# Attention over 9,216 positions: both row tiles of the second product on one chunk, each in a bank of its own

## What was changed

Both row tiles work on the same chunk in every step. Row tile 0 sums in bank 0 of `zbank`, row tile 1 in bank 1. VectorE adds first bank 0 and then bank 1 to `acc`, the second add waiting for the first. TensorE begins the second product of a chunk only when both adds of the chunk before are done; before, there was one add per chunk and a bank was refilled two chunks later. The lag of the second product is 10 steps for both row tiles (it was 10 and 11), that of the adds 11 (it was 12), and one step at the end falls away.

```diff
-LOW_LAG = 10
-UP_LAG = LOW_LAG + 1
+Z_LAG = 10
-ADD_LAG = UP_LAG + 1
+ADD_LAG = Z_LAG + 1
...
             if c < TAIL:
-                return zbank[:, c % 2, :]
+                return zbank[:, row, :]
...
-                low, up = NCH * t + j - LOW_LAG, NCH * t + j - UP_LAG
-                has_low, has_up = 0 <= low <= LAST, up >= 0
-                if has_low:
-                    group, at = place(low)
-                    if at in v_piece_at:
-                        pe.wait_ge(v_made, len(V_PIECES) * group + v_piece_at[at] + 1)
-                    if low >= 2 and t < TG:
-                        pe.wait_ge(added, low - 1)
...
+                c = NCH * t + j - Z_LAG
+                group, at = place(c)
+                if at in v_piece_at:
+                    pe.wait_ge(v_made, len(V_PIECES) * group + v_piece_at[at] + 1)
+                if c and t < TG:
+                    pe.wait_ge(added, c)
...
                 for b in range(G):
-                    if has_low:
-                        last = second_product(0, low, b, b == 0, low >= TAIL and b == G - 1)
-                    if has_up:
-                        if b == 0 and up < TAIL:
-                            pe.wait_ge(z_done, NCH * t + j - LOW_LAG)
-                        last = second_product(1, up, b, up >= TAIL and b == 0, b == G - 1)
+                    for row in range(2):
+                        last = second_product(row, c, b, b == 0, b == G - 1)
...
-                        act.wait_ge(z_done, NCH * t + j - SLOTS + UP_LAG - LOW_LAG + 1)
+                        act.wait_ge(z_done, NCH * t + j - SLOTS + 1)
...
-                dve.wait_ge(z_done, NCH * t + j - ADD_LAG + 2)
+                dve.wait_ge(z_done, c + 1)
                 if group == GROUPS:
                     dve.wait_ge(out_stored[at], 32)
-                if group % GROUPS == 0:
-                    ins = nc.vector.tensor_tensor(acc[:, at, :], z_place(c, 1), raw[:, at, :], ALU.add)
-                elif group % GROUPS == SWAP:
+                before = raw if group % GROUPS == 0 else acc
+                nc.vector.tensor_tensor(acc[:, at, :], z_place(c, 0), before[:, at, :], ALU.add).then_inc(low_added, 1)
+                dve.wait_ge(low_added, c + 1)
+                if group % GROUPS == SWAP:
                     ins = nc.vector.scalar_tensor_tensor(acc[:, at, :], z_place(c, 1), W_b, acc[:, at, :],
                                                          ALU.add, ALU.add)
```

More of the change, by code:

```diff
@@ L53, in attention_kernel @@
     LAST = TG * NCH - 1
-    TAIL = TG * NCH - LOW_LAG
+    TAIL = TG * NCH - Z_LAG
     assert C * 2 == P and N % CHUNK == 0 and N % GM == 0 and B == 2
@@ L305, in second_products @@
             def second_products(t, j, between):
-                low, up = NCH * t + j - LOW_LAG, NCH * t + j - UP_LAG
-                has_low, has_up = 0 <= low <= LAST, up >= 0
-                if has_low:
-                    group, at = place(low)
-                    if at in v_piece_at:
-                        pe.wait_ge(v_made, len(V_PIECES) * group + v_piece_at[at] + 1)
-                    if low >= 2 and t < TG:
-                        pe.wait_ge(added, low - 1)
[L315 to L321, removed]
-                for b in range(G):
-                    if has_low:
-                        last = second_product(0, low, b, b == 0, low >= TAIL and b == G - 1)
-                    if has_up:
-                        if b == 0 and up < TAIL:
-                            pe.wait_ge(z_done, NCH * t + j - LOW_LAG)
-                        last = second_product(1, up, b, up >= TAIL and b == 0, b == G - 1)
+                c = NCH * t + j - Z_LAG
[4 more added lines that the diff above has]
+                    pe.wait_ge(added, c)
+                if t == TG:
+                    n = c - TAIL
+                    if n < RING:
+                        held = filled[len(filled) - RING + n]
+                        pe.wait_ge(probs_made, UNITS * held[1] + held[2] + 1)
+                    else:
+                        pe.wait_ge(added, c - RING + 1)
+                for b in range(G):
+                    for row in range(2):
+                        last = second_product(row, c, b, b == 0, b == G - 1)
                     if b == G - 2:
@@ L422, in between @@
                             make_variance(1, slot("variance", 1))
-                    if NCH * t + j >= LOW_LAG:
+                    if NCH * t + j >= Z_LAG:
                         second_products(t, j, between)
@@ L429, in _ @@
             turns(turn)
-            for j in range(NCH, NCH + UP_LAG - NCH):
+            for j in range(NCH, Z_LAG):
                 second_products(TG, j, lambda: None)
@@ L524, in take_yv @@
                                         v_bias.unsqueeze(1).to_broadcast([P, G, C]), ALU.add).then_inc(yv_read, 1)
[L526 to L530, removed]
             def add_z(t, j):
@@ L625, in _ @@
             turns(turn)
-            for j in range(NCH, NCH + ADD_LAG - NCH):
+            for j in range(NCH, ADD_LAG):
                 add_z(TG, j)
```

## What the kernel has to compute

```python
def conv1x1(x, w, b):
    return jnp.einsum('bchw,oc->bohw', x, w) + b[None, :, None, None]

def block(frame, theta_w, theta_b, phi_w, phi_b, W_w, W_b):
    x = conv1x1(frame, theta_w, theta_b).reshape(B, C, N).transpose(0, 2, 1)
    y = conv1x1(frame, phi_w, phi_b).reshape(B, C, N)
    scores = jnp.einsum('bnc,bcm->bnm', x, y)
    attn = jax.nn.softmax(scores, axis=1)
    z = jnp.einsum('bnm,bmc->bnc', attn, x)
    z = z.transpose(0, 2, 1).reshape(B, C, H, W)
    return conv1x1(z, W_w, W_b)

# group norm over 32 groups of channels, then the block, then the residual
out = x + block(group_norm(x), ...)
```

## Baseline

| | before |
|---|---|
| median of 3 runs | 2288.95 us (2288.09 to 2289.5) |
| the profiled execution's own time | 2288.86 us |
| its span in the profile | 2287.1 us |
| PE busy | 2261.4 us (99%) |
| DVE busy | 1913.0 us (84%) |
| ACT busy | 1486.1 us (65%) |
| POOL busy | 238.8 us (10%) |
| share of PE in the chain that ended last | 98% |
| adds to `acc` at line 548 | 395, 692 ns each |
| maxima (line 553) | 1296, 1218 ns each |

### Profiler output for the unedited kernel

One profiled execution on the slowest core, in us unless ns is written; L12 is line 12 of the kernel. 1 busy time (PEld: TensorE's weight loads), 2 busy tenths in 40 slices (PEclk: granted clock), 3 DMA queues, 4 the chain that ended last, 5 costly groups with the idle time before them and its releaser, 6 DMA issues.

```text
span 2287.1 us, 49674 instructions
## 1 busy us (share of the span) xinstructions
PE 2261.4 (99%) x21716; PEld 1061.8 (46%) x21716; DVE 1913.0 (84%) x2173; ACT 1486.1 (65%) x2643; POOL 238.8 (10%) x195
## 2 busy tenths in 40 slices
PE   6999999999999999999999999999999999999999
PEld 2444444444444444444444444444444444444444
DVE  7888888888888888889888888888888888888886
ACT  5666666666666666666666666666666666666662
POOL 0100011000100011000100011000100011000100
PEclk9999999999999999999999999999999999999999
DMA  2000000000000000001120000000000000000001
GB/s 62 6 6 8 11 7 7 7 12 6 7 6 8 11 7 7 6 16 43 48 48 6 12 7 6 7 12 7 6 7 6 11 7 6 6 12 7 3 3 42
DMA packets 22200, 29.28 MB, mean 13 GB/s; under 512 B 4384, under 2 KB 16736, under 8 KB 21984
## 3 DMA queue, kind: packets, MB, share of 16 engines
q1 hardware_dynamic: 21440, 24.81, 4.2%
q10 hardware_dynamic: 544, 1.31, 0.2%
HBM read 16.76 MB, written 4.72 MB: 9 GB/s over the span
## 4 chain that ended last, share of the span: by engine, by line
PE 98%; DVE 1%; ACT 0%; DMA 0%; issue 0%; ACTq 0%; DVEq 0%
PE ring L291 48%; PE zbank L300 48%; PE ring L300 1%; DVE neg_max L553 1%; ACT probs L452 0%; PE ring L374 0%; PE ring L365 0%; DMA raw<-x 0%; DVE bn L586 0%; ACTq L436 0%; PE ring L342 0%; PE ring L383 0%; DVE acc L545 0%; DVE y L512 0%; DVE y L495 0%
## 5 line engine op out<-in xcount | busy, mean ns | idle before, releaser
L452 ACT ACTIVATE probs<-ring,neg_max 128x1024 f32<-128x1024 f32 x1296 | 1434.0, 1111 | 753.1 <-DVE neg_max L553 753.1
L553 DVE TENSOR_REDUCE neg_max<-ring 128x1 f32<-128x1024 f32 x1296 | 1510.6, 1218 | 75.0 <-PE ring L291 73.9
L291 PE MATMUL ring<-raw,y 64*64 64x512 f32 x10368 | 1220.4, 590 | 6.3 <-ACT probs L452 5.3
L300 PE MATMUL zbank<-probs,v_scaled 64*64 64x512 f32 x10128 | 1199.6, 589 | 0.0
L291 PEld LDWEIGHTS ring<-raw,y 64*64 64x64 f32 x10368 | 513.5, 133 | 613.2 <-issue 554.6
L300 PEld LDWEIGHTS zbank<-probs,v_scaled 64*64 64x64 f32 x10128 | 504.7, 133 | 556.4 <-issue 556.2
L548 DVE TENSOR_TENSOR acc<-zbank,acc 128x512 f32<-128x512 f32 x395 | 273.1, 691 | 224.7 <-PE zbank L300 222.5
L650 POOL TENSOR_TENSOR v_scaled<-v,factor 128x192 f32<-128x192 f32 x144 | 161.9, 1152 | 1995.9 <-DVE factor L578 1995.9
L452 ACT ACTIVATION_READ_ACCUMULATOR probs<-ring,neg_max 128x1 f32 x1296 | 252.2, 195 | 0.0
L632 POOL TENSOR_SCALAR x_group<-x_group,mean,rstd 128x384 f32<-128x384 f32 x47 | 77.5, 1649 | 24.2 <-DVE rstd L500 24.2
L519 DVE TENSOR_SCALAR y<-ring,made_weights,rstd 128x192 f32<-128x192 f32 x47 | 22.4, 477 | 22.1 <-PE ring L374 22.1
(11 more groups left out here) (51 smaller groups left out, 105.1 us busy)
## 6 DMA issues: line engine op xcount, KB each, us to landing
x_group<-x SPq DMA_DIRECT2D x96, 96.0 KB, 2.5
out<-acc SPq DMA_DIRECT2D x36, 128.0 KB, 2.3
y<-y SPq DMA_DIRECT2D x94, 48.0 KB, 1.9
raw<-x SPq DMA_DIRECT2D x19, 128.0 KB, 2.6
stage<-x SPq DMA_DIRECT2D x18, 128.0 KB, 2.7
raw<-x SPq DMA_DIRECT2D x4, 256.0 KB, 7.0
raw<-x ACTq DMA_DIRECT2D x4, 256.0 KB, 6.6
wide_sb<-wide_weights ACTq DMA_DIRECT2D x1, 128.5 KB, 9.3
```

The lines of the kernel that those rows point to most:

```text
L291: last = nc.tensor.matmul(ring[half * C:(half + 1) * C, place_in, r * HALF:(r + 1) * HALF], y[rows, t % 2, m0:m0 + C], raw[rows, j, :], st ...
L300: last = nc.tensor.matmul(z_place(c, row)[h * C:(h + 1) * C, :], v_scaled[rows, group % 2, j, b, :], probs[rows, c % SLOTS, b, h * HALF:(h ...
L452: nc.scalar.activation(probs[:, (NCH * t + j) % SLOTS, b, :], ring[:, slot("scores", t, k), :], ACT.Exp, bias=neg_max[:, t % 2, k:k + 1], ...
L553: nc.vector.tensor_reduce(neg_max[:, t % 2, k:k + 1], ring[:, slot("scores", t, k), :], AX.X, ALU.max, negate=True).then_inc(max_taken, 1)
```

## A guess before measuring

The prediction took TensorE, 99% busy, to bound the kernel. Joins 35, the `y` and `v` step 14 and statistics 4, less 2 for the merged half step, gave 51 us more: 2338 us, 8 times in 10 between 2305 and 2375.

## Timing with the edit

Run time went up by 0.71%.

| | before | after |
|---|---|---|
| median | 2288.81 us (2288.09 to 2289.5, 6 runs) | 2305.07 us (2304.9 to 2305.35, 6 runs) |
| span in the profile | 2287.1 us | 2303.3 us |
| DVE busy | 1913.0 us (84%) | 2157.6 us (94%) |
| share of PE in the chain that ended last | 98% | 93% |

The ratio is 1.0071, 95% interval [1.0061, 1.0081]: 16.3 us slower. The direction is the predicted one; the size is a third of the predicted 51 us. The time itself, 2305.07 us, lies at the very end of the predicted range of 2305 to 2375 us.

What follows compares the result with a forecast made beforehand.

Steps and rivals of the forecast that it cites:

- An ordinary step just fits: Mid-group step of one chunk, 5.15 us: the second add's delay of about 0.57 us stays within the 0.77 us tolerance.
- The second add moves the maxima by 0.57 us: VectorE, every chunk: a chained add of 0.72 us, partly hidden by 0.17 us idle, delays maxima and exponentials about 0.57 us.
- The group's end brings 0.2 us of lateness into the next step: At the group's end the joined maxima leave 0.36 us where 0.57 is wanted, so 0.2 us late.
- The tolerance is about 0.77 us: Ring slot's 0.55 us plus loads some 0.2 us ahead; 1.5 us lateness leaves 0.74 us TensorE wait per group, 35 us.
- The step with `y` and `v`: It takes its own ring slot, so later scores wait for earlier probabilities: about 0.3 us per group, 14 us.
- The nine steps with statistics: Steps with statistics have 0.20 us left and run over by some 0.45 us each, 4 us in all.
- The merged half step: Half-filled first and last steps become one, saving at most 2.6 us; counted as 2 us in the sum.
- The other side: TensorE's queue absorbs the joins, only the merged half step counts: 2287 us; chance of within 0.2%: 0.07.
- TensorE's wait for the banks, a rival: Rival in the experiments: TensorE waits for the previous chunk's adds, as every chunk needs both banks; no chance given.

## Looking back

### Why the direction was right and the size three times too large

The main cause of the 16.3 us is the second add's place in front of the maxima, and it is shown: with that add alone left out the kernel took 2285.95 us (before the change: 2288.8); with a second operation of its size put into the kernel before, on its old banks, that kernel took 2307.62 us. The path is VectorE's maximum, ScalarE's exponential, the ring slot, TensorE's load for the next scores. It is short of slack in one step of nine: with the second add left out only where the sums are joined, the kernel took 2290.32 us, and with all adds kept but the join moved behind the third maximum 2290.76 us.

Point by point:

- *An ordinary step just fits.* Right: it stayed at 5.15 us. VectorE's idle time before the adds went from 0.81 to 0.34 us in most steps.
- *The second add moves the maxima by 0.57 us.* Too much. From the start of the scores to the first maximum it was 1.17 us (1006.08 to 1007.25) and is 1.58 us (1007.26 to 1008.84): 0.41 us. The chained adds start 0.72 us apart as forecast, but the maximum, which waits for nothing then, starts 0.61 us after the second add, 0.08 us before that add's end. The Trainium skill has this in "Perfetto Trace Analysis", section "Optimizing Scalar/DVE Operations": part of an operation's profiled length overlaps the next instruction; the trace agrees for independent neighbours and not for chained ones. The adds also begin 0.06 us sooner against the scores (0.25 us after their start, not 0.31).
- *The group's end brings 0.2 us of lateness into the next step.* Hardly any. The joined maxima put the adds 0.27 us behind the start of the scores instead of 0.25 us: the idle 0.34 us took them up.
- *The tolerance is about 0.77 us; the join, with 1.5 us of lateness, overruns it by 0.74 us in each of 48 groups, 35 us.* This is the term that failed: it measured 0.30 us a join, 13.7 us in all. The mechanism was right; the lateness was taken too large and the tolerance too small, and both errors make the overrun larger. The last maxima of the join's step end 5.83 us after its scores began (1049.54 less 1043.71), those of an ordinary step before the change 4.66 us (1010.74 less 1006.08): 1.17 us late, not 1.5. And the loads have more room than the 0.2 us that was assumed: in the join's next step the third block's loads came 0.68 us behind their usual time, and only 0.30 us reached the second product. So a load may be 0.38 us late for free, and the tolerance is 0.55 plus 0.38 less 0.05 us from the exponential's end to the load it lets go (1049.64 to 1049.69): 0.88 us. 1.17 less 0.88 is 0.29 us, and the steps show 0.30 us, after 45 of the 47 joins: 13.7 us. So errors of 0.3 and 0.1 us in the two numbers more than doubled their small difference. The trace of the kernel before already had a floor for the loads' room: behind a join they came 0.26 us late (1044.08 where 1042.53 plus 1.29 was their time), and the step kept its 5.15 us.
- *The step with `y` and `v` loses 0.3 us, 14 us in all.* Wrong: it and the step behind it last 10.7 us together, before and after. A wait for the probabilities is there, once a group: the loads of the matmuls that make `y` and `v` waited for them 47 times, 27.3 us in all, against 2 times before. But it costs no time. That it fits into the same room of the loads as above is likely and not shown by a run.
- *The nine steps with statistics lose 4 us.* The sum came close, 3.9 us, but by luck: only 1.4 us is in the group that holds eight of the nine steps. There VectorE is full, one add to the next is 5.31 us, and a step runs over by some 0.16 us, not 0.45. The other 2.5 us are in the next group, where VectorE also makes the last statistics, the means and the inverse root; which of these costs what no run isolates.
- *The merged half step gives back 2 us.* Right: the end is 1.7 us shorter, and with the second add left out the whole kernel is 2.9 us shorter than before.
- *The other side, that TensorE's queue absorbs the joins and the time is 2287 us.* It did not come true, but it was near: with 0.3 us less delay at each join the time would be some 2291 us (2305.07 less 13.7), and the kernel with the join moved behind the third maximum took 2290.76 us.

TensorE's wait for the banks, a rival, was bounded by the trace (4.0 us in 8 waits), and in the kernel before with a second operation in every step, on the old banks, which come free a chunk ahead, the steps were as long as in the changed kernel. Why two banks are needed at all if both row tiles work on one chunk no run here shows; the Trainium skill states it in "PSUM — Partial Sum Buffer", section "PSUM bank collisions raise a hardware error": different row tiles may not write one bank at the same time. Running one row tile a chunk behind, as the kernel before did, bought one add instead of two.

### What to carry to other kernels

Where work is added to an engine that is off the critical path, ask first how late its result may come in each kind of step, and take that room from a step that is already late in the trace: how late it is, and whether the step's length moved. A rare piece of work that used the same room (here a join of 0.75 us once in nine steps) is where the bill comes; moving it behind what the bottleneck waits for can be worth nearly the whole loss (14.3 of 16.3 us here), with the added work kept. When the forecast is a small rest between two delays of similar size, its range should be that of the delays, not of the rest.

### What the hardware showed that was not expected

PEld's busy share fell from 46% to 34% (1061.8 to 789.8 us) with the same 21716 loads of 133 ns and an unchanged ordinary step. In an ordinary step four loads cover 0.15 us instead of 0.20, that is, they lie on top of each other more; the matmuls of a half step cover 2.76 instead of 2.80 us. It is not the order of banks: the kernel before with a second operation of the add's size in every step (a null add) shows 34% as well, the changed kernel without its second add 46%. It goes with the loads' waits for the probabilities: there are 566 in the changed kernel and 563 in the one before with the null add, but 84 in the one before and 85 in the changed one without its second add. By which way, the runs don't show. The Trainium skill, "Perfetto Trace Analysis", section "Identifying the Most-Contended Engine", judges how near TensorE is to its limit by the time of all weight loads added up over the window. That is another figure than the share here, which counts loads that lie on top of each other once: added up, 21716 loads of 133 ns are some 2890 us in both kernels, more than the whole span. So neither tells the room that is left in this kernel, and the share fell by a quarter while the ordinary step stayed at 5.15 us; the measured length of a step says more.
